# Keys and queries of the first attention computed and loaded per pair of batches

## The edit

The tokens are now loaded by pairs: h0 and h1 hold the key weight and the first pair's tokens for the two feature halves (256 + 256 columns each), h2 the second pair's tokens for both halves (512 columns, in a tile `hk2`). The constants leave h2 and ride with the query weight in wq (512 + 64 columns). The order of the loads becomes h0 h1 wq msk h2, the rest as before.

Keys become `K.c.m.kt`: pair c, block m, feature half kt, each 256 columns into a bank of its own per (c, m); `Ke.c.m` evicts 256 columns. Queries become `Q.c`: four matmuls of 128 columns, both blocks of pair c in one bank; `Qe.c.m` evicts 128 columns twice, and Qe.c.1 follows Qe.c.0. The scores of a pair wait for that pair's keys and queries alone. `qs`, `Ke`, `k1h`, `WS`, `cbe` and `qbs8`, which read constants, wait for wq in place of h2. No arithmetic changes.

`ORDER` and `BANKS` are new throughout. TensorE begins with both K of the first pair, then Q.0, Q.1, s.0.0, s.0.1, and only then the keys of the second pair and V.0. Some steps change their engine: snp.0.2 goes to GpSimd, WSe.0 and one more k1h to ScalarE, ScalarE has 25 instead of 22 pe, VectorE 7 instead of 10, and VectorE 7 instead of 5 Np, GpSimd 25 instead of 27.

```diff
 ORDER = {
     "PE":
-        "K.1.0 K.0.0 K.0.2 K.1.2 K.0.1 Q.1 Q.0 K.1.1 s.0.0 s.0.1 V.0 s.1.0 s.1.1 t0.0.1 V.1 WS t0.0.0 t0.0.2 t0.0.3 "
-        "k1.0.0 o.0 t0.1.0 t0.1.2 t0.1.1 t0.1.3 O.0 o.1 k1.1.1 k1.1.0 Vp.3 y.0 O.1 W1.0.0 W1.0.1 W1.0.2 W1.0.3 W2.0.0 "
-        "W2.0.1 W2.0.2 W2.0.3 Vp.2 y.1 avg.0 k1.0.1 var.0 W1.1.0 W1.1.1 Vp.1 Vp.0 q1.0.0 W1.1.3 W1.1.2 S.1 S.3 S.0 "
+        "K.0.1.0 K.0.0.0 K.0.0.1 K.0.1.1 Q.0 Q.1 s.0.0 s.0.1 K.1.1.0 K.1.0.0 K.1.1.1 K.1.0.1 V.0 s.1.0 s.1.1 t0.0.1 V.1 "
+        "t0.0.0 t0.0.3 WS t0.0.2 k1.0.0 o.0 t0.1.1 t0.1.2 t0.1.0 t0.1.3 O.0 o.1 Vp.3 k1.1.0 k1.1.1 y.0 O.1 W1.0.0 "
+        "W1.0.1 W1.0.2 W1.0.3 W2.0.0 W2.0.1 W2.0.2 W2.0.3 Vp.2 y.1 avg.0 k1.0.1 var.0 W1.1.1 W1.1.0 Vp.0 Vp.1 q1.0.0 "
...
     "DVE":
-        "qs mk Qe.0 Ke.1 smax.0.1 smax.0.3 smax.0.2 smax.0.0 sn.0.1 Ve.0 snp.0.1 smax.1.3 smax.1.2 sn.0.3 smax.1.0 "
-        "smax.1.1 sn.0.0 sn.0.2 Ve.1 te.0.1 snp.0.2 sn.1.0 cbe te.0.0 sn.1.1 te.0.2 te.0.3 sn.1.2 WSe.0 k1h.0.0.0 WSl.0 "
-        "sn.1.3 snp.1.3 o1.0 qbs8 te.1.1 k1h.0.0.1 yy.0 WSe.1 WSl.1 k1l.0.0.0 o1.1 k1l.1.1.1 k1h.1.0.1 k1l.0.0.1 "
-        "k1l.1.0.1 yy.1 w2s.1 hs.0.0 k1h.1.1.0 hs.0.2 hs.0.3 k1l.1.1.0 X1.0 bn.0 k1l.1.0.0 dd.0 k1h.0.1.1 rs.0 "
-        "k1l.0.1.0 xn.0 xs.0 k1l.0.1.1 Vpe.1.1 q1h.0.0.1 q1l.0.0.1 Vpe.0.0 q1l.0.0.0 X.1.1 X.1.0 X.0.0 X.0.1 X.3.1 N.1 "
+        "qs mk Qe.0.0 Qe.0.1 smax.0.1 smax.0.0 smax.0.2 Ke.1.1 smax.0.3 sn.0.1 Ke.1.0 snp.0.1 sn.0.0 Ve.0 smax.1.0 "
+        "sn.0.3 smax.1.1 te.0.1 smax.1.2 sn.0.2 sn.1.0 te.0.0 te.0.3 smax.1.3 cbe sn.1.1 te.0.2 sn.1.2 WSe.1 Ve.1 WSl.1 "
+        "sn.1.3 snp.1.3 o1.0 WSl.0 te.1.0 yy.0 w2s.0 k1l.0.0.1 o1.1 qbs8 Vpe.3.1 k1h.1.0.0 k1l.1.0.0 k1l.0.0.0 yy.1 "
+        "k1h.1.1.1 k1h.1.0.1 hs.0.1 hs.0.2 hs.0.3 k1l.1.0.1 X1.0 bn.0 k1l.1.1.1 dd.0 rs.0 k1l.1.1.0 xn.0 xs.0 k1l.0.1.0 "
+        "k1h.0.1.1 Vpe.0.1 q1h.0.0.0 q1l.0.0.1 q1l.0.0.0 k1l.0.1.1 X.1.1 X.1.0 X.3.1 X.0.1 X.0.0 N.1 X.3.0 X.2.1 X.2.0 "
...
     "ACT":
-        "Ke.0 Qe.1 sexp.0.1 sexp.0.3 sexp.0.0 sexp.0.2 sexp.1.0 sexp.1.1 sexp.1.2 sexp.1.3 o0.0 te.1.0 te.1.2 te.1.3 "
-        "sq.0 o0.1 k1h.1.1.1 yn.0 ye.0 tabg gelu.0.0 gelu.0.1 gelu.0.2 gelu.0.3 Vpe.3.0 k1h.1.0.0 sq.1 yn.1 Vpe.3.1 "
-        "ye.1 k1h.0.1.0 Vpe.2.1 gelu.1.1 gelu.1.0 Vpe.2.0 Vpe.0.1 q1h.0.0.0 Vpe.1.0 gelu.1.3 gelu.1.2 tabe E.1.1 E.1.0 "
+        "Ke.0.0 Ke.0.1 Qe.1.0 Qe.1.1 sexp.0.1 sexp.0.0 sexp.0.3 sexp.0.2 sexp.1.0 sexp.1.1 sexp.1.2 sexp.1.3 WSe.0 o0.0 "
+        "te.1.1 te.1.2 te.1.3 k1h.0.0.1 k1h.0.0.0 sq.0 o0.1 yn.0 ye.0 tabg gelu.0.0 sq.1 gelu.0.1 gelu.0.2 gelu.0.3 "
+        "yn.1 k1h.1.1.0 Vpe.3.0 ye.1 k1h.0.1.0 Vpe.2.0 Vpe.2.1 gelu.1.1 gelu.1.0 Vpe.0.0 Vpe.1.0 q1h.0.0.1 Vpe.1.1 "
...
     "POOL":
-        "l1ks cs.0 xop snp.0.3 snp.0.0 snp.1.0 snp.1.1 snp.1.2 cs.1 w2s.3 rr.0 w2s.2 w2s.0 hs.0.1 l1qs rr.1 rp.0 hs.1.0 "
-        "hs.1.1 hs.1.2 hs.1.3 Np.1.0 Np.1.1 Np.0.1 Np.0.0 Np.3.0 Np.3.1 rp.1 Np.2.1 Np.2.0 Np.4.0 Np.5.0 Np.6.0 Np.5.1 "
+        "cs.0 cs.1 l1ks snp.0.0 snp.0.3 snp.0.2 snp.1.0 snp.1.1 snp.1.2 xop rr.0 w2s.1 w2s.2 hs.0.0 w2s.3 rr.1 l1qs "
+        "rp.0 hs.1.0 hs.1.1 hs.1.2 hs.1.3 Np.1.0 Np.1.1 Np.0.0 Np.0.1 Np.3.0 Np.3.1 Np.2.0 Np.2.1 rp.1 Np.4.0 Np.5.1 "
...
     "SP":
-        "h0 h2 h1 wq msk wv ctx l1w xq wo2 w2 w1 out.0 out.1",
+        "h0 h1 wq msk h2 wv ctx l1w xq wo2 w2 w1 out.0 out.1",
...
-    add("qs", after_=[("h2",)])
-    for m in range(2):
-
-        add("K", m, 0, after_=[("h0",)], banks=[("K", m)])
-        add("K", m, 2, after_=[("h2",), ("K", m, 0)])
-        add("K", m, 1, after_=[("h1",), ("K", m, 2)])
-        add("Ke", m, after_=[("K", m, 1), ("h2",)], empties=("K", m))
-        add("Q", m, after_=[("h0",), ("h2",), ("h1",), ("wq",)], banks=[("Q", m)])
-        add("Qe", m, after_=[("Q", m), ("qs",)], empties=("Q", m))
+    add("qs", after_=[("wq",)])
+    for c in range(2):
+        for m in range(2):
+
+            add("K", c, m, 0, after_=[("h0",), ("h2",) if c else None], banks=[("K", c, m)])
+            add("K", c, m, 1, after_=[("h1",), ("K", c, m, 0)])
+            add("Ke", c, m, after_=[("K", c, m, 1), ("wq",)], empties=("K", c, m))
+        add("Q", c, after_=[("h2",) if c else ("h0",), ("h1",), ("wq",)], banks=[("Q", c)])
+        add("Qe", c, 0, after_=[("Q", c), ("qs",)])
+        add("Qe", c, 1, after_=[("Q", c), ("qs",), ("Qe", c, 0)], empties=("Q", c))
...
-                if name == "h1":
-                    e.dma_start(hk[1][:, :], h1_d[:, :]).then_inc(loads[name], 16)
-                elif name in ("h0", "h2"):
-                    z = slice(0, 512) if name == "h0" else slice(512, 768 + SM_FIRST)
-                    e.dma_start(hk[0][:, z], h0_d[:, z]).then_inc(loads[name], 16)
+                if name == "h0":
+                    e.dma_start(hk[0][:, :], h0_d[:, :]).then_inc(loads["h0"], 16)
+                elif name == "h1":
+                    e.dma_start(hk[1][:, :], h1_d[:, :]).then_inc(loads["h1"], 16)
+                elif name == "h2":
+                    e.dma_start(hk2[:, :, :], h2_d.rearrange("p (k n) -> p k n", k=2)).then_inc(loads["h2"], 16)
                 elif name == "wq":
-                    e.dma_start(wq[:, :, :], wq_d.rearrange("p (k n) -> p k n", k=2)).then_inc(loads["wq"], 16)
+                    e.dma_start(wqs[:, :], wq_d[:, :]).then_inc(loads["wq"], 16)
...
-                    m, kt = key
+                    c, m, kt = key
                     if kt == 0:
-                        take(("K", m))
-                    w.wait_ge(loads[f"h{kt}"], 16)
-                    pb, c = bank[place["K", m]], slice(m * 128, (m + 1) * 128)
-                    if kt == 1:
-                        mm(pb[:, :], wk[1][:, c], hT[1][:, :, :], False, True).then_inc(pe_steps, 1)
+                        take(("K", c, m))
+                        w.wait_ge(loads["h0"], 16)
+                        if c:
+                            w.wait_ge(loads["h2"], 16)
                     else:
-                        mm(pb[:, kt * 128:kt * 128 + 256], wk[0][:, c], hT[0][:, kt:kt + 2, :], kt == 0,
-                           False).then_inc(pe_steps, 1)
+                        w.wait_ge(loads["h1"], 16)
+                    mm(bank[place["K", c, m]][:, 0:256], wk[kt][:, m * 128:(m + 1) * 128], hT[kt][c][:, :, :], kt == 0,
+                       kt == 1).then_inc(pe_steps, 1)
                 elif name == "Q":
-                    m, = key
-                    pb, = take(("Q", m))
-                    w.wait_ge(loads["h0"], 16)
-                    w.wait_ge(loads["h2"], 16)
+                    c, = key
+                    pb, = take(("Q", c))
+                    w.wait_ge(loads["h2" if c else "h0"], 16)
                     w.wait_ge(loads["h1"], 16)
                     w.wait_ge(loads["wq"], 16)
-                    for kt in range(2):
-                        t = mm(pb[:, 0:256], wq[:, kt, m * 128:(m + 1) * 128], hT[kt][:, :, 64:128], kt == 0, kt == 1)
+                    for m in range(2):
+                        for kt in range(2):
+                            t = mm(pb[:, m * 128:(m + 1) * 128], wq[:, kt, m * 128:(m + 1) * 128], hT[kt][c][:, :, 64:128],
+                                   m == 0 and kt == 0, kt == 1)
...
-                    w.wait_ge(*done("Q", m))
+                    c, m = key
+                    w.wait_ge(*done("Q", c))
                     w.wait_ge(*done("qs"))
+                    if m:
+                        w.wait_ge(*done("Qe", c, 0))
                     for h in range(2):
                         t = e.tensor_scalar(
-                            QD[:, m, :, h, :], bank[place["Q", m]][:, 0:256].rearrange("p (b t) -> p b t", b=NB),
+                            QD[:, m, 2 * c:2 * c + 2, h, :],
+                            bank[place["Q", c]][:, m * 128:(m + 1) * 128].rearrange("p (b t) -> p b t", b=2),
                             qs[:, h:h + 1], qbs[:, m, h:h + 1], ALU.mult, ALU.add)
...
```

More of the change, by code:

```diff
@@ L160, in plan @@
     add("l1qs", after_=[("xq",)])
-    add("qbs8", after_=[("h2",)])
-    add("WS", after_=[("l1w",), ("h2",)], banks=[("WS", g) for g in range(2)])
-    add("cbe", after_=[("WS",), ("h2",)])
+    add("qbs8", after_=[("wq",)])
+    add("WS", after_=[("l1w",), ("wq",)], banks=[("WS", g) for g in range(2)])
+    add("cbe", after_=[("WS",), ("wq",)])
     for g in range(2):
@@ L244, in build @@
         bank = [es.enter_context(nc.psum_tensor(f"bank{i}", [128, 512], F32)) for i in range(8)]
-        hk = [sb(f"hk{kt}", [128, 768 + (SM_FIRST if kt == 0 else 0)]) for kt in range(2)]
-        small = hk[0][:, 768:768 + SM_FIRST]
+        hk, hk2 = [sb(f"hk{kt}", [128, 512]) for kt in range(2)], sb("hk2", [128, 2, 256])
+        wqs = sb("wqs", [128, 512 + SM_PAD])
+        small = wqs[:, 512:512 + SM_FIRST]
         def sm(name):
@@ L457, in _ @@
                     pb = [bank[place["s", c, r]] for r in range(4)]
-                    for x in lasts(("Qe", m), ("Ke", m), ("mk",)):
+                    for x in lasts(("Qe", c, m), ("Ke", c, m), ("mk",)):
```

(5 more changed lines are left out.)

65 lines of the change are left out of this document (33 added, 32 removed), and 52 rows, old and new, of tables (BANKS, ORDER).

## What the kernel has to compute

```python
h = concatenate([ctx, x], axis=1)                      # 32 x 128 x 256
q = (x @ q_w + q_b).reshape(b, 64, 16, 16)
kv = (h @ kv_w + kv_b).reshape(b, 128, 16, 16, 2)      # keys, values
attn = softmax(where(mask, q k^T / 16, -inf))
o = (attn v) @ out_w + out_b + x
out = gelu(rmsnorm(o, postnorm_w) @ mlp_w1 + b1) @ mlp_w2 + b2 + x
```

```python
xn = (out - mean) * rsqrt(var + 1e-5) * gamma + beta
att = softmax((Wq xn + bq)^T (Wk ctx + bk) / 8)        # 256 x 256 per head
result = out + Wo (att (Wv ctx + bv)) + bo
```

## Where the time went without the edit

| | us |
|---|---|
| median of the timed runs | 106.29 |
| profiled execution, its own time | 106.41 |
| its span (first to last instruction, slowest core) | 104.2 |
| TensorE matmul busy | 93.7 (90%) |
| VectorE busy | 82.7 (79%) |
| ScalarE busy | 76.2 (73%) |
| GpSimd busy | 57.9 (56%) |

### One profiled run, no edit

One profiled execution on the slowest core, in us unless ns is written; L12 is line 12 of the kernel. 1 busy time (PEld: TensorE's weight loads), 2 busy tenths in 40 slices (PEclk: granted clock), 3 DMA queues, 4 the chain that ended last, 5 costly groups with the idle time before them and its releaser, 6 DMA issues.

```text
span 104.2 us, 2466 instructions; the slowest of 8 cores (101.5 to 104.2 us)
## 1 busy us (share of the span) xinstructions
PE 93.7 (90%) x928; PEld 74.5 (71%) x928; DVE 82.7 (79%) x180; ACT 76.2 (73%) x271; POOL 57.9 (56%) x69
## 2 busy tenths in 40 slices
PE   0679998599999995999999999999999999999990
PEld 0544856477777895778998898776998698859650
DVE  0114069999999999789999899998999989979601
ACT  5000507999968777366999999999999999996700
POOL 1000069566997959302764999167921997359300
PEclk9999999999999999999999999999999999999999
DMA  3989999910000000000000000000000010000001
GB/s 72 147 246 319 284 369 319 317 57 0 6 3 0 0 0 0 6 0 0 0 0 9 0 0 0 3 6 0 0 0 6 0 50 0 6 0 0 0 0 50
DMA packets 1891, 5.94 MB, mean 57 GB/s; under 512 B 212, under 2 KB 600, under 8 KB 1624
## 3 DMA queue, kind: packets, MB, share of 16 engines
q1 hardware_dynamic: 1880, 5.79, 18.8%
HBM read 5.53 MB, written 0.26 MB: 56 GB/s over the span
## 4 chain that ended last, share of the span: by engine, by line
PE 46%; DVE 31%; ACT 9%; DMA 6%; POOL 2%; POOLq 1%; SPq 1%; issue 1%
PE bank L410 38%; PE bank L608 8%; ACT probs L971 7%; DMA hk<-in_h 6%; DVE nm L680 5%; DVE nm L829 3%; DVE probsT L696 3%; DVE probs L690 3%; DVE k1l L801 3%; DVE k1h L795 3%; POOL probs L1050 2%; DVE hml L769 2%; ACT probsT L979 2%; POOLq L237 1%; DVE probs L841 1%; DVE att L675 1%
## 5 line engine op out<-in xcount | busy, mean ns | idle before, releaser
L1050 POOL TENSOR_TENSOR probs<-probs,rs 128x512 f32<-128x512 f32 x27 | 28.7, 1089 | 12.7 <-DVE rs L836 12.7
L971 ACT ACTIVATE probs<-bank,nm 128x256 f32<-128x256 f32 x64 | 29.7, 512 | 0.6 <-DVE nm L829 0.5
L829 DVE TENSOR_REDUCE nm<-bank 128x2 f32<-128x512 f32 x32 | 20.6, 677 | 0.4
L608 PE MATMUL bank<-wvi,probs 128*128 128x128 f32 x128 | 16.2, 277 | 0.2 <-POOL probs L1050 0.2
L971 ACT ACTIVATION_READ_ACCUMULATOR probs<-bank,nm 128x1 f32 x64 | 15.7, 245 | 0.0
L608 PEld LDWEIGHTS bank<-wvi,probs 128*128 128x128 f32 x128 | 13.9, 142 | 1.8 <-POOL probs L1050 0.5
L410 PE MATMUL bank<-probsT,Vp 128*64 128x256 f32 x128 | 14.9, 383 | 0.0
L889 ACT ACTIVATE probs<-bank,nm 128x128 f32<-128x128 f32 x32 | 11.2, 400 | 3.5 <-DVE nm L680 3.4
L979 ACT COPY probsT<-bank 128x512 f32<-128x512 f32 x22 | 12.4, 605 | 1.8 <-PE bank L608 1.5
L410 PEld LDWEIGHTS bank<-probsT,Vp 128*64 128x64 f32 x128 | 8.7, 137 | 4.7 <-issue 0.3
L410 PE MATMUL bank<-hk 128*128 128x256 f32 (+1 forms) x12 | 6.9, 725 | 4.3 <-DMA hk<-in_h 4.3
(11 more groups left out here) (120 smaller groups left out, 210.4 us busy)
## 6 DMA issues: line engine op xcount, KB each, us to landing
w<-in_w SPq DMA_DIRECT2D x2, 1024.0 KB, 14.9
wo<-in_wo SPq DMA_DIRECT2D x1, 576.0 KB, 11.6
CX<-in_ctx SPq DMA_DIRECT2D x1, 512.0 KB, 9.0
xq<-in_xq SPq DMA_DIRECT2D x1, 512.0 KB, 10.5
hk<-in_h SPq DMA_DIRECT2D x1, 384.0 KB, 6.4
l1w<-in_l1w SPq DMA_DIRECT2D x1, 384.0 KB, 9.7
wvi<-in_wv SPq DMA_DIRECT2D x1, 320.0 KB, 7.2
hk<-in_h SPq DMA_DIRECT2D x1, 256.0 KB, 2.6
```

What stands on the lines that cost most here:

```text
L608: t = e.transpose(pb[:, a:a + 128], probs[:, ring(i, j), qh, kh * 128:(kh + 1) * 128], ident)
L829: e.tensor_reduce(nm1[:, ring(i, j), :], bank[place["S", i, j]][:, :].rearrange("p (q t) -> p q t", q=2), AX.X, ALU.max, negate=True).then ...
L971: t = e.activation(probs[:, k, qh, :], bank[place["S", i, j]][:, qh * 256:(qh + 1) * 256], ACT.Exp, bias=nm1[:, k, qh:qh + 1], scale=1.0, ...
L1050: e.tensor_tensor(probs[:, k, :, :], probs[:, k, :, :], rs1[:, k, :].unsqueeze(2).to_broadcast([128, 2, 256]), ALU.mult).then_inc(pool_ste ...
```

## A guess before measuring

Bound: the latest core's T plus a fixed R, VectorE setting its front, TensorE the rest. Core 6: -2.4 - 0.7 + 0.3 = -2.8, span 101.4; core 1 102.2; latest 101.6, with 2.2 around it 103.8 us (102.8 to 104.8).

## Measured

Faster: a run takes 3.0% less time than it did.

The changed kernel takes 103.06 us (median of 5 runs, 102.86 to 104.62), the kernel before beside it 106.29 (5 runs, 106.08 to 106.90): a ratio of 0.970, interval 0.965 to 0.976. The profiled execution took 104.13 us, with a span of 102.0 on its slowest core. So the kernel became 3.2 us faster; the prediction said 2.5. All ratios, and the medians called compared, leave out runs that lie over 1.5% above the fastest of their kernel or have one die at a lower clock; the other medians are of all runs.

What follows compares the result with a forecast made beforehand.

Steps and rivals of the forecast that it cites:

- T: Start of VectorE's first reduction, opening the first attention's softmax; taken as 13.3 us on the latest core, between 11.8 and 14.8.
- step (4): VectorE from T to X1.0: 1.3 us less work; bounds a gain of 1.3 and a loss of 0.4, taken 0.7 less.
- R: Span minus T, all behind the first reduction: one fixed length, 88 us expected on undisturbed cores.
- (1): Loads ahead of the scores: bytes hardly change, order does; h1 lands at 5.8 us, wq 8.1, h2 9.0.
- (2): TensorE ahead of the scores: only the first pair's K and both Q remain; T 2.4 us less on core 6.
- (3): Second pair's keys behind the scores: hidden by ScalarE's exponentials by 0.3 us; value taken 0.
- (5): Second attention: three probsT copies move to ScalarE, two ahead of the last exponential; cost 0 to 1.2 us, taken 0.3.
- A: Rival: TensorE's low clock level lasts through K.1 and V.0, R grows by 3.7 us; 108.9 us, chance 0.07.
- C: Rival: nothing gained, since h2 lands at 11.5 us and gates the start; 105.9 us or so, chance 0.07.
- B: Rival: only the start pays; VectorE's 1.3 us not won, ScalarE's two copies cost 1.2 in full; 105.2 us, chance 0.20.
- D: Rival: all of it; early clock rise on all cores, T at most 12.3, R -1.1; 102.0 us, chance 0.16.

Runs made afterwards that it cites:

- e3: The kernel before plus eight matmuls of ones at TensorE's start, ahead of the first load; compared median 104.34 us, ratio 0.992.
- e5: The changed kernel with the mask's load and mk first, as in e4, plus the eight matmuls of ones of e3; 103.68 us, ratio 0.980.
- e4: The changed kernel with the mask's load issued ahead of wq and mk ahead of qs on VectorE; 103.10 us, ratio 0.981.
- e2: The changed kernel with the second pair's four key matmuls moved ahead of the scores; 104.54 us, ratio 0.993.
- e7: The changed kernel with its loads in the order h0 h2 h1 wq msk, same tiles and bytes; 105.41 us, ratio 1.000.
- e8: The changed kernel with xop ahead of GpSimd's first snp, cs.1 behind the last, and one ScalarE k1h behind o0.1; 106.19 us, ratio 1.003.
- e11: The changed kernel with one of ScalarE's two k1h ahead of sq.0 moved behind o0.1; 102.83 us, ratio 0.975.
- e10: The changed kernel with two probsT copies back from ScalarE to VectorE and two Np back from VectorE to GpSimd; 103.66 us, ratio 0.983.
- e1: The changed kernel's loads, K and Q steps and head, with the orders and banks of the kernel before behind them; 104.69 us, ratio 0.987.
- e6: The kernel before with the changed kernel's orders and banks behind the scores; 104.5 us, ratio 0.989.

## Looking back

### Why the prediction was right, and where its terms missed

The forecast was 103.8 us against 103.06, inside its own range. That it came this near is partly luck: T was taken 1.3 us too long and step (4) 0.7 us too short, and the two misses partly cancel.

*What bounds the kernel: right.* Every core of the changed kernel again has one R, 88.7 to 89.1, over T from 11.2 to 13.3. That the cores differ by the rise of TensorE's clock is shown by e3.

*(1) Loads.* h1 cost no wait, right. The queries were forecast as two bursts, behind wq and behind h2 at 9.0; they are one burst of 16 records, as h2 was there in time (e5 shows it at 8.56 and 8.82). wqs was forecast at 8.1. Its landing is read on VectorE's first row: 7.91 on core 0, 6.78 on core 6 (L655 there), 7.37 on core 3 of e4. Interpolating by bytes gave the latest core, not the others.

*(2) T: the direction and the parts right, its size too small.* The three parts are each seen: K.1 (e2: about 1.5 us), the load order (e7: up to 2.0 in T), and the clock (e3: 0.9 in time). They overlap and do not add up. Taken for the latest core was 13.3, from a rise at 12.4 as on core 6 before. Core 0 in the profiled execution was just that case: queries all at the low level, T 13.27. In three of the five runs no core stood apart like it. Solving core 6's row of 2.50 us as the prediction solved its 3.15 (x + y = 2.50, x + 2y = 3.78) gives x = 1.2 us at the low level and a rise near 8.6, with T 11.38. The latest core of those runs has 12.0: -3.7 us against 15.7, where -2.4 was taken. The step assumed that the rise would stay where the old pattern of waits had put it. With the rises estimated in this way for all profiled executions without the filling matmuls, every rise behind 10.3 us is on a core whose TensorE had waited 0.68 to 1.09 us for a load while at the low level: before cores 4 and 6 (0.68 and 0.88 us, rises near 12.8 and 12.4), after core 0 (0.73, 11.7), e7's cores 2, 4 and 6 (0.86, 1.09 and 0.76, 12.1, 12.6 and 10.4). The new order removes the wait for h1, and wqs alone can still cause one. That the waits are the cause was not tested by itself.

*(3) K.1 behind T costs nothing: right*, by e2 (R 88.7 to 88.9 either way) and by ScalarE's exponentials without a gap. On core 0, which was at the low level longest, the exponentials had none either, so the cover of 0.3 us was enough.

*(4) VectorE from T to X1.0: wrong.* Forecast -0.7, measured 0.0 (27.57 and 27.57). Up to sn.1.3 ScalarE is the bound: its exponentials run from 0.7 to 12.0 us behind T without a gap, before and after, and what VectorE saves there comes back as 0.66 us of idle. Behind sn.1.3 VectorE's queue did set yy.0 before, and there its shorter list was worth something: from the start of snp.1.3 to yy.0 e8 needs 2.59 us, the kernel before 3.22. But the change also moved xop beside snp.1.3, which then takes 1.59 us instead of 0.80, and the changed kernel needs 3.27. The prediction counted nothing to 0.3 for xop, by when it ends, and nothing for what it does to VectorE's operation beside it. From yy.0 to X1.0 it is 12.0 us in both. sq.0 did start 0.28 later by ScalarE's two more splits, and gelu.0.0 0.4; both were caught up before X1.0, and e11, which moves one split away, changes X1.0 by nothing.

*(5) The second attention: its size right, its reason not shown.* +0.3 was taken for two more copies on ScalarE; fin.1 is 0.26 later and R 0.3 longer. e10 takes two of these copies away and loses more, but it moves two Np as well, so it does not settle what the copies cost. e1 and e6 pin the loss to the new orders or banks behind X1.0, between the first E and the last exponential; which step of them it is stays open.

*The sum* for a run without a late core: -3.7 + 0.0 + 0.3 = -3.4 on the slowest span, 104.2 to 100.8, and 103.06 follows. In the profiled execution -2.4 of T and +0.2 of R give 102.0.

*The rivals.* A (the low level lasts, 108.9) did not come: on core 0 it lasted to the scores, and the exponentials still had no gap. The Trainium skill, "TensorE: Matmul & The Clock Gate", section "HAM oscillation — how this bites in real kernels", tells of a kernel whose TensorE drops to the low clock at each wait for DMA and starts the next work cold. Core 0 and e7's cores 2 and 4 agree in direction, with waits of 0.73 to 1.09 us and queries at the low level. e7's core 3 does not: it waited 1.00 us for h1 behind its rise, and its queries took 2.05 us. C (h2 as the gate) did not come; no row of the changed kernel waits on h2. B had step (4) right, VectorE's time not won for the exponentials' and xop's sake, but its T was too late, and R grew by 0.3 where it added 1.0 for ScalarE's copies. D had T right (at most 12.3, without a late core) and R wrong: its 102.0 asked for R -1.1. The outcome is D's start with B's front, and the forecast lay between the two.

### What to carry to other kernels

On many cores the time is that of the last one: look for what differs between the cores first (here the moment when TensorE's clock rises), since a change that only cuts the spread is worth more than any mean shows. An engine that is busy 12.39 of 12.40 us need not be the bound of the whole stretch: here ScalarE held the chain up to 12.0 us behind T and VectorE's queue only what came after. Follow the chain from mark to mark before you count work taken off an engine as won. An operation that is moved on another engine can also lengthen its new neighbour (snp.1.3 beside xop), so price what will run beside it. And when the start moves forward by 3 us, the order behind it must be looked through for operations whose loads were covered until now (e1, e8), and for the next load that sets a floor (e11).

### What the runs showed of the hardware that was not expected

- The same program's rise of TensorE's clock came at very different moments on eight cores: the eight query matmuls took 3.78 us on core 0, 2.50 on core 6 and 2.05 on core 3 of one execution. The late rises are on cores that had waited 0.68 to 1.09 us for a load at the low level; on e7's core 3 a wait of 1.00 us behind the rise left the queries at 2.05 us.
- A granted clock of 0.81 for a 10 us stretch, with 0.93 and 0.97 beside it, and R 90.4 against 88.9 at a clock of 1.0 (e5, cores 3 and 1). Means of 0.95 to 0.99 on four cores and more came on one chip only, with and without filling matmuls, in the kernels with the new head (e5, e7, e8). With the old head on the same chip e6 had 1.0 in its four runs, and the kernel before 0.98 on two cores at most in its 23.
- VectorE's scaling of 128x512 takes 0.79 to 0.86 us where GpSimd's xop is done before (the kernel before, e3, e8; in e1 too, but for core 1 with 1.56 us, where another GpSimd operation of two inputs ran beside it) and 1.53 to 1.67 us beside xop, in every profiled kernel that has it there. GpSimd's second operation then takes 1.72 us instead of 1.27.
